# The copy of the second payload moves from GpSimd to a transfer of SyncE, in the first stage of a routed feed-forward and attention kernel

## The edit

SyncE gets one transfer per block, from the first payload to the second inside SBUF, as soon as the block is normed. Three of them stand before the loads of the expert weights in its program, the others behind. GpSimd has no copies left; it waits for the block's transfer, the gates and the positions, and then issues the eight scatters.

```diff
+        pay1_copied = sems("pay1_copied", RB)
...
                 sp.wait_ge(k["consts"], 1)
                 sp.dma_start(pairs[E * CAP:E * CAP + DUMMY * 2 * P, :].rearrange("(e p) r -> p e r", p=P),
                              pad_rows[:, :, :]).then_inc(k["pads_written"], 16)
+                def second(b):
+                    sp.wait_ge(k["normed"], b + 1)
+                    sp.dma_start(PAY[:, b % RB, 1, :, 0:D], PAY[:, b % RB, 0, :, 0:D]).then_inc(pay1_copied[b % RB], 16)
+
+                for b in range(3):
+                    second(b)
                 st3 = stage[:, :].rearrange("p (e g f) -> p e g f", e=E, g=2)
                 sp.dma_start(st3[:, :, 0, :], w_in_e.rearrange("e d f -> d e f")).then_inc(k["weights_loaded"], 16)
                 sp.dma_start(st3[:, :, 1, :], w_sw_e.rearrange("e d f -> d e f")).then_inc(k["weights_loaded"], 16)
                 sp.dma_start(WOE[:, :].rearrange("p (e c d) -> p e c d", e=E, c=FC),
                              w_out_e.rearrange("e (c p) d -> p e c d", p=P)).then_inc(k["weights_loaded"], 16)
+                for b in range(3, NB):
+                    second(b)
                 sp.wait_ge(k["weights_loaded"], 48)
                 sp_pad(sp, 0)
...
                 for b in range(NB):
-                    for h in range(2):
-                        half = slice(h * BT // 2, (h + 1) * BT // 2)
-                        if h == 0:
-                            pool.wait_ge(k["normed"], b + 1)
-                        pool.tensor_copy(PAY[:, b % RB, 1, half, 0:D], PAY[:, b % RB, 0, half, 0:D]).then_inc(k["pay1"], 1)
-                        if h == 0:
-                            pool.wait_ge(k["gated"], b + 1)
-                            pool.wait_ge(k["placed"], b + 1)
-                        pool.wait_ge(k["pay1"], 2 * b + h + 1)
-                        for j in range(h * BT // 2, (h + 1) * BT // 2):
-                            for c in range(TOPK):
-                                pool.indirect_dma_start(
-                                    pairs, bass.IndirectOffsetOnAxis(ap=POS[:, b % RB, j, c:c + 1], axis=0),
-                                    PAY[:, b % RB, c, j, :], None).then_inc(scattered1[b % RB], 16)
+                    pool.wait_ge(k["gated"], b + 1)
+                    pool.wait_ge(k["placed"], b + 1)
+                    pool.wait_ge(pay1_copied[b % RB], 16 * (b // RB + 1))
+                    for j in range(BT):
+                        for c in range(TOPK):
+                            pool.indirect_dma_start(
+                                pairs, bass.IndirectOffsetOnAxis(ap=POS[:, b % RB, j, c:c + 1], axis=0),
+                                PAY[:, b % RB, c, j, :], None).then_inc(scattered1[b % RB], 16)
```

## The computation

```python
def _L0_ffn_ref(x_bsD, router_DE, w_in_shared_FD, w_out_shared_DF, w_swiglu_FD, w_in_eDF, w_swiglu_eDF, w_out_eFD):
    x_aD = x_bsD.reshape(-1, d)
    scores_aE = x_aD @ router_DE                       # 8 experts
    topv_aK, topi_aK = jax.lax.top_k(scores_aE, TOP_K) # 2 of them
    ...
    routed_in_EaD = x_aD[None, :, :] * gates_Ea[:, :, None]
    mid_EaF = jnp.einsum('ead,edf->eaf', routed_in_EaD, w_in_eDF)
    sw_EaF = jnp.einsum('ead,edf->eaf', routed_in_EaD, w_swiglu_eDF)
    h_EaF = jax.nn.silu(mid_EaF) * sw_EaF
    out_EaD = jnp.einsum('eaf,efd->ead', h_EaF, w_out_eFD)
    shared_aF = jax.nn.silu(x_aD @ w_in_shared_FD.T) * (x_aD @ w_swiglu_FD.T)
    ...
x = x + 0.5 * _L0_ffn_ref(_layernorm(x), ...)
x = x + _L0_attn_ref(_layernorm(x), ...)
x = x + 0.5 * _L0_ffn_ref(_layernorm(x), ...)
```

## The kernel as it stood

| | |
|---|---|
| median of the runs | 1065.51 us |
| the profiled execution | 1067.39 us |
| its span in the profile | 1065.6 us |
| mean granted TensorE clock | 0.917 of full speed |
| TensorE matmuls busy | 857.5 us, 80% |
| VectorE busy | 643.9 us, 60% |
| ScalarE busy | 552.2 us, 52% |
| GpSimd busy | 669.3 us, 63% |
| scatters of the first stage (L411), 128 | 126.4 us, 987 ns each |

### One profiled run, no edit

How to read it: one execution, slowest core, us unless ns; L and a number is a source line. 1 busy time by engine, 2 the same in 40 slices (tenths; PEclk the granted TensorE clock), 3 DMA queues, 4 the chain that set the end, 5 groups by cost and what they waited for, 6 DMA issues and landing times. The chain is left out here.

```text
span 1065.6 us, 19495 instructions
## 1 busy us (share of the span) xinstructions
PE 857.5 (80%) x5857; PEld 737.0 (69%) x5857; DVE 643.9 (60%) x2022; ACT 552.2 (52%) x1662; POOL 669.3 (63%) x701
## 2 busy tenths in 40 slices
PE   4666886188988898369999999955989888884897
PEld 3555775178888888326777767744979888883786
DVE  6666876145555454247899987854545545451675
ACT  3224331055566565279888878722655655562332
POOL 4777777536766767470788886765466676674321
PEclk9887888689999999779999999996899999997899
DMA  9411113123322333150122111114232332321653
GB/s 239 161 46 46 46 46 83 40 77 88 86 83 88 91 86 86 58 155 18 52 76 76 59 38 37 39 38 99 70 84 81 88 86 81 88 84 61 189 151 107
DMA packets 112920, 88.01 MB, mean 83 GB/s; under 512 B 13426, under 2 KB 102132, under 8 KB 112820
## 3 DMA queue, kind: packets, MB, share of 16 engines
q1 hardware_dynamic: 94816, 51.08, 18.3%
q0 software_dynamic: 17280, 35.69, 10.0%
q10 hardware_dynamic: 724, 0.01, 0.0%
HBM read 43.68 MB, written 43.04 MB: 81 GB/s over the span
## 5 line engine op out<-in xcount | busy, mean ns | idle before, releaser
L820 POOL DMA_INDIRECT results<-YO,XS x284 | 306.1, 1078 | 168.2 <-ACT YO L855 95.6
L802 DVE TENSOR_TENSOR HT<-bank,SG 128x512 f32<-128x512 f32 x142 | 98.2, 691 | 182.9 <-PE bank L888 76.7
L886 PE MATMUL bank<-XSH,WX 128*128 128x256 f32 x568 | 176.2, 310 | 3.0 <-issue 2.7
L992 POOL DMA_INDIRECT pairs<-PAY,POS x128 | 134.2, 1049 | 63.7 <-issue 32.9
L887 PE MATMUL bank<-XSL,WX 128*128 128x256 f32 x568 | 164.7, 290 | 1.7 <-issue 1.7
L888 PE MATMUL bank<-XSH,WX 128*128 128x256 f32 x568 | 164.0, 289 | 0.5 <-issue 0.4
L411 POOL DMA_INDIRECT pairs<-PAY,POS x128 | 126.4, 987 | 58.1 <-issue 38.2
L904 PE MATMUL bank<-WOE,HT 128*128 x1136 | 157.1, 282 | 0.8 <-DVE HT L802 0.7
L904 PEld LDWEIGHTS bank<-WOE,HT 128*128 128x128 f32 x1136 | 140.5, 195 | 6.1 <-issue 1.9
L844 ACT ACTIVATE XG<-XS 128x128 f32<-128x128 f32 x284 | 113.5, 401 | 48.4 <-DMA XS<-pairs 47.7
L894 PE MATMUL bank<-ident,XG 128*128 128x128 f32 x284 | 59.4, 293 | 73.0 <-ACT XG L844 61.4
(11 more groups left out here) (197 smaller groups left out, 1778.7 us busy)
## 6 DMA issues: line engine op xcount, KB each, us to landing
XS<-pairs SPq DMA_DIRECT2D x142, 130.0 KB
Y<-results SPq DMA_DIRECT2D x32, 256.0 KB
YF<-results SPq DMA_DIRECT2D x32, 256.0 KB, 3.3
results<-YO,XS POOLq DMA_INDIRECT x284
pairs<-PAY,POS POOLq DMA_INDIRECT x256
out<-X SPq DMA_DIRECT2D x16, 256.0 KB, 2.5
pairs<-pad_rows SPq DMA_DIRECT2D x16, 130.0 KB
pairs<-pad_rows SPq DMA_DIRECT2D x1, 1040.0 KB
```

Source lines behind the costliest of these rows:

```text
L802: dve.tensor_tensor(HT[:, i % 2, :], bank[4 + i % 2][:, :], SG[:, i % 2, :], ALU.mult)\
L820: pool.indirect_dma_start(results, bass.IndirectOffsetOnAxis(ap=XS[:, u, j, AT_DEST:AT_DEST + 1].bitcast(U32), axis=0), YO[:, u, j, :], No ...
L886: pe.matmul(ps, WX[:, i % 2, 1, w], hi, start=True, stop=False)
L992: pool.indirect_dma_start(pairs, bass.IndirectOffsetOnAxis(ap=POS[:, b % AB, j, c:c + 1], axis=0), PAY[:, b % AB, c, j, :], None).then_inc ...
```

## On the chip

New time over old: 1.0325, so slower.

The changed kernel takes 1099.78 us (median of 8 runs, 1097.8 to 1104.69) against 1065.52 us before (8 runs in the same comparison): a ratio of 1.0325, with an interval from 1.0306 to 1.0344. It is slower, by 34 us in the median. The profiled execution took 1094.76 us with a span of 1093.0 us; against the span before, 1065.6 us, that is 27.4 us more. It was the fastest of the changed kernel's executions, so some 7 us of the 34 stand in no trace.

What follows compares the result with a forecast made beforehand. GpSimd was taken to bound the first stage; its last scatter would move from 208.4 to about 192 us, a gain of about 16 us with later stages unchanged, giving 1049.5 us (8 in 10: 1044 to 1057 us).

Steps and rivals of the forecast that it cites:

- VectorE and TensorE make blocks hardly faster than GpSimd would then scatter them: First stage: from block 8's positions at 110.0 us, eight blocks at 10.2 to 10.3 us end at 191.6 to 192.4 us.
- GpSimd's own sum: First stage, GpSimd: copies cost about 1.3 us a block, about 21 us in all; eight scatters take about 10.2 us.
- The start: First transfer queues on SyncE behind loads until about 27 us; first scatter at 28 us, 16 blocks end about 192 us.
- The way to the other side: Transfers share DMA engines, scatters take 1.55 us instead of 1.27, first stage ends 226 us, kernel 1083 us; chance slower 0.05.
- Weights asked for later: First stage: the expert weights, though loaded later, should be there long before the eighth block needs them.
- the later stages: After the first stage's last scatter: the later stages keep their lengths, so the first-stage gain of about 16 us stays.

## Review

### Why the prediction was wrong

**The main cause.** In the first stage GpSimd without its copies issues scatters of 0.97 us with gaps of 0.30 us and no longer pause. Without a pause the first stage took 13.0 us a block instead of 11.8 us, and the whole kernel 1099.8 us instead of 1065.5 us. The traces show the way: in such runs the results of TensorE's matmuls come late to those who wait for them. Around the longest wait ScalarE waited 16.40 us, and VectorE 10.25 us, for matmuls whose records had ended some 9 us earlier, and both went on about 2 us after the run of scatters was over. VectorE's positions, which GpSimd needs for the next block, were late in turn. GpSimd then stood still eight times, 42.6 us in sum, each time until 0.8 us after these positions were written. That pauses are what is missing was shown by giving them back. A wait per block that nothing needs, 1.6 us long, brought the changed kernel from 1099.8 to 1074.8 us; GpSimd's copies put back as useless work beside the transfers gave 1074.5 us. With no transfers and no copies, and the first scatter as early as before, the kernel still took 1094.9 us. How the pause helps is less sure than that it does: late completions remain with it (with the wait per block 30 of 85 updates came over 3 us late, against 33 of 77), and only the long ones go (3 over 8 us late, against 15).

**The step that failed: "VectorE and TensorE make blocks hardly faster than GpSimd would then scatter them", taken as a rate that does not depend on GpSimd.** Block 8's positions were ready at 110.0 us before, and eight blocks at 10.2 to 10.3 us were set behind that. But the rate of VectorE and TensorE had been read from a trace in which GpSimd paused for 0.7 us and 1.2 us in every block. Without the pauses the same engines, with the same instructions, were slower: block 8's positions were ready at 131.4 us, and from block 2 to block 15 the positions came 13.5 us apart instead of 10.6 us. The trace of before held a sign of the late results, though not of what they would cost: ScalarE's waits on the `up` matmuls had an unexplained part, 22.9 us in 60 to 180 us. It was 62.2 us after the change, but 57.7 us in the kernel before with its two copies together, which lost nothing.

**GpSimd's own sum was right and worth nothing.** The copies did cost about 1.3 us of GpSimd's time per block, and scatters in a row did take 1.27 us each, so that eight take 10.2 us. GpSimd looked like the bound that could be lowered because it had hardly any idle time; but the results it waits for came slower without its pauses. Wherever pauses were given back, the block was at 11.9 to 12.0 us again, and no kernel was faster than the one before.

**The start was right.** The first transfer was forecast behind the loads and the write of the pads, and the first scatter at 28 us; it came at 26.99 us. GpSimd had been idle for 20.64 us then, the first part of it until the block was normed; the transfer was issued at 16.34 us and landed at 26.0 us. The Trainium skill, page "DMA: Bandwidth & Descriptors", section "Queues, rings and completion order", says that each DMA engine consumes the descriptors of a ring in their order. The trace agrees: this transfer took 9.7 us behind the loads that SyncE had issued earlier, and the one of block 8, issued at 106.39 us with no loads ahead of it, about 2.5 us. The delay of 8 us against the start before, at 19.25 us, is most of what remains of the loss once the pauses are back: with the copies put back the first scatter came 8.9 us later than before, at 28.12 us, and the kernel took 1074.5 us against 1066.3 us of the kernel before in that comparison.

**The way to the other side was named, with the wrong cause and too small a chance.** The forecast gave 0.05 to slower, by transfers that share the DMA engines and stretch the scatters to 1.55 us. A scatter took 990 ns on average after the change and 987 ns before, and with the transfers left out the median was still 1094.9 us, only 5 us of the 34 won back (one of the four runs took 1083.3 us).

**Weights asked for later, and the later stages.** The weights were forecast to be there long before the eighth block, and the later stages to keep their lengths. Both held: the loads were done by about 39 us, and from the last scatter of the first stage to the end it was 857.2 us before and 857.5 us after. The granted clock in 60 to 180 us fell from 0.83 to 0.76, but with the wait per block it was 0.77 and 25 us were won back, so it is not the cause.

### What to carry to other kernels

An engine that is busy almost all the time is not yet a bound that can be lowered: look for waits of others that end late without a reason in the records ("remote" behind a matmul that has long ended), and see what the busy engine was doing when they ended. Where GpSimd issues scatters in a row beside matmuls that others wait for, try a pause of the size that helped here, 1.2 to 1.6 us per eight scatters, and fill it with work that has to be done anyway: here two copies (1074.5 us) cost no more than an empty wait of 1.6 us (1074.8 us). If work is taken off such an engine, try it with the pause kept, for instance by a wait for the scatters just issued. Here that brought the loss down to about that of the late start, but no gain. And a new transfer on a queue that has just been filled with loads comes in behind them; here that cost about 8 us at the start.

### What the runs showed of the hardware that was not expected

Back-to-back indirect transfers issued by GpSimd (0.97 us each, 0.30 us apart) go with late completions of TensorE, up to 13.9 us late in the changed kernel, while updates of VectorE and ScalarE in the same stage came at most 1.5 us late. One pause of 1.2 to 1.6 us per eight scatters is enough to let the stage run at 11.9 to 12.0 us a block; gaps of 0.3 us, with or without a short memset in them, are not (12.9 to 13.7 us a block). With a pause completions still come late, up to 13.3 us in the run with one addition per block, but few of them by over 8 us (0 to 9 of about 80, against 15 to 19 without).

The Trainium skill, page "SBUF — State Buffer", section "SBUF: two separate sides", says of the engines' ports that "PE, ACT, and DVE's dedicated pair never wait on anyone". These runs do not show by which way TensorE's completions are held, so they do not speak against the sentence on the ports; but they show that completions can come 10 us and more late while GpSimd issues.

Left open: by which way they are held, and whether the matmuls run late or only their semaphore updates come late. In the run without any transfer of the second payload it happened too (1094.9 us, 13.7 us a block), so those transfers are not needed for it; whether GpSimd's work of issuing or the traffic of the scatters does it was not separated. How long a pause has to be was tried at 0.3 us and at 1.2 us and above only, not between.
